# Second group norm, typed features and second convolution in one program, with the segment tables made inside it

**Trace summary.** One profiled execution on the slowest core, in us unless ns is written; L12 is line 12 of the kernel. 1 busy time (PEld: TensorE's weight loads), 2 busy tenths in 40 slices (PEclk: granted clock), 3 DMA queues, 4 the chain that ended last, 5 costly groups with the idle time before them and its releaser, 6 DMA issues. The chain is left out here.

```text
span 2869.5 us, 44288 instructions
## 1 busy us (share of the span) xinstructions
PE 2217.8 (77%) x9605; PEld 1412.0 (49%) x9605; DVE 2185.3 (76%) x7098; ACT 1348.6 (47%) x3211; POOL 1798.5 (63%) x1837
## 2 busy tenths in 40 slices
PE   7999766666777988888888668878887588878882
PEld 3555345433444544333333346656665466656661
DVE  8999678777765938888888837777778667777777
ACT  2777530000003445555555366666662556665653
POOL 1777377777771017777777157777774377777770
PEclk6999868888787999999999767888888778888886
DMA  2333233333333443333333144444442344444441
GB/s 82 88 83 92 83 94 105 105 105 105 105 104 101 153 137 103 103 103 103 104 103 104 54 145 131 137 138 130 138 131 60 108 131 139 131 138 130 138 113 45
DMA packets 157182, 315.74 MB, mean 110 GB/s; under 512 B 34429, under 2 KB 97129, under 8 KB 157033
## 3 DMA queue, kind: packets, MB, share of 16 engines
q0 software_dynamic: 84992, 221.88, 28.4%
q1 hardware_dynamic: 70272, 90.34, 9.3%
q10 hardware_dynamic: 1768, 1.83, 0.2%
HBM read 257.51 MB, written 56.23 MB: 109 GB/s over the span
## 5 line engine op out<-in xcount | busy, mean ns | idle before, releaser
L875 POOL DMA_INDIRECT a_rows<-feature_table,by_src_take x832 | 802.0, 964 | 474.7 <-issue 230.9
L1698 POOL DMA_INDIRECT p_rows<-node_table,by_dst_take x832 | 790.3, 950 | 370.7 <-issue 244.9
L931 PE MATMUL a_bank<-a_rows,a_hots 128*128 128x256 f32 x1664 | 586.6, 457 | 184.2 <-DMA a_rows<-feature_table,by_src_take 88.4
L1913 PE MATMUL p_bank<-p_rows,p_hots 128*128 128x272 f32 x1664 | 595.1, 499 | 74.1 <-DVE p_rows L1738 72.4
L1729 DVE TENSOR_TENSOR acc<-acc,p_bank 128x272 f32 x832 | 358.7, 431 | 247.0 <-issue 121.8
L931 PEld LDWEIGHTS a_bank<-a_rows,a_hots 128*128 128x128 f32 x1664 | 299.5, 214 | 433.8 <-issue 242.6
L1913 PEld LDWEIGHTS p_bank<-p_rows,p_hots 128*128 128x128 f32 x1664 | 366.5, 240 | 189.5 <-issue 81.6
L649 DVE TENSOR_TENSOR acc<-acc,a_bank 128x256 f32 x832 | 348.6, 419 | 89.3 <-PE a_bank L931 63.7
L626 DVE TENSOR_SCALAR a_hots<-col,by_src_local,weight 128x128 f32<-128x128 f32 x848 | 293.8, 348 | 96.0 <-issue 56.0
L1074 PE MATMUL f_py<-w_sb,f_ht 128*128 128x512 f32 (+1 forms) x800 | 322.9, 547 | 6.8 <-ACT f_ht L1042 6.8
L1738 DVE TENSOR_TENSOR p_rows<-p_rows,p_p_weights 128x512 f32<-128x512 f32 x416 | 277.1, 675 | 0.1
(11 more groups left out here) (409 smaller groups left out, 3367.4 us busy)
## 6 DMA issues: line engine op xcount, KB each, us to landing
feature_table<-f_y SPq DMA_DIRECT2D x50, 896.0 KB, 4.2
p_lists<-local_rows SPq DMA_DIRECT2D x52, 512.0 KB, 4.1
a_rows<-feature_table,by_src_take POOLq DMA_INDIRECT x832, 2.7
p_rows<-node_table,by_dst_take POOLq DMA_INDIRECT x832
node_table<-h SPq DMA_DIRECT2D x10, 660.0 KB, 3.4
w_sb<-in_L_gnn_conv_w SPq DMA_DIRECT2D x4, 896.0 KB, 8.9
sorted_codes<-code_i,dest POOLq DMA_INDIRECT x160
out<-x_sb SPq DMA_DIRECT2D x4, 640.0 KB
```

The costliest lines, as they stand in the source:

```text
L875: pool.indirect_dma_start(rows[:, c % RING, :], None, table, bass.IndirectOffsetOnAxis(ap=E.take[:, c:c + 1], axis=0)).then_inc(arrived[c ...
L931: pe.matmul(banks[u % len(banks)][:, 0:CH], hot[:, u % PAIR, :], rows[:, u, :], start=True, stop=True).then_inc(done, 1)
L1698: pool.indirect_dma_start(rows[:, c % SLOTS, 0:HROW], None, node_table, bass.IndirectOffsetOnAxis(ap=E.take[:, c:c + 1], axis=0)).then_inc ...
L1913: pe.matmul(banks[c % BANKS][:, 0:ACCW], hot[:, c % SLOTS, :], rows[:, c % SLOTS, :], start=True, stop=True).then_inc(summed, 1)
```

**Starting point.**

- time, median of 3 runs: 2874.42 us (2870.49 to 2875.58)
- profiled execution, its own time: 2871.25 us
- span of the profile: 2869.5 us
- busy share: PE, DVE, ACT, POOL: 77%, 76%, 47%, 63%
- gathers of both convolutions (L875): 832, 802.0 us busy, 964 ns each
- stores of the feature tables: 50 of 896 KB, 4.2 us from issue to landing

**Computes.**

```python
row, col = (edge_index[0], edge_index[1])      # src, dst
h = silu(dual_gn(x, batch_id, gn1_w, gn1_b))
h = graph_conv(h, row, col, edge_type, conv1_w)
h = silu(dual_gn(h, batch_id, gn2_w, gn2_b))
h = graph_conv(h, row, col, edge_type, conv2_w)
return h + x
...
def graph_conv(x, row, col, etype, W):
    idx = row * 7 + etype
    s = segment_sum(x[col], idx, N * 7)
    cnt = segment_sum(ones, idx, N * 7)
    return (s / maximum(cnt, 1)[:, None]).reshape(N, 7 * C) @ W
...
# attention, twice: softmax over the edges of each dst (and the node itself), then a weighted sum
e = leaky_relu(s[src] + d[dst]); alpha = segment_softmax(e, dst)
out = segment_sum(h[src] * alpha, dst) + b
```

**Change tried.** The second group norm, the second typed features and the second convolution become one program without barriers. It holds 64 gather buffers instead of 32, and GpSimd may fetch the first 64 chunks as soon as the blocks that their rows lie in are stored: `Needs` works out, for 16 sets of four chunks (j, j+17, j+34, j+51), the highest dst block among their rows, and the gathers of a set wait for so many stored blocks. The features use three store buffers instead of five, and the transposed input lies in `x_sb`, which is loaded again later. The ranking and moving of the edges by dst is gone: since the edges are sorted by dst, `Windows` writes their codes to HBM in order, reads for each chunk two rows of 128 around its first edge, shifts them into place on VectorE, and turns them, all during the features. The segment tables are made in a pause of VectorE, TensorE and ScalarE after 320 chunks of the convolution (`PAUSE` = 20 turns of 16), with the same operations as before; the store of the by-node lists, the attention weights' load and the second load of x are issued beside it.

```diff
-LAG = 4
 EXTRA = 48
+DEEP = 64
+WIDE_DEEP = 68
+SPANS_C = -(-CHUNKS // P)
...
+def hot_and_add(nc, S, E, v, own, hot, weight, accs, width, banks, hot_ready, added, done, beside=None, pause=None):
...
+    def turns(first_turn, last_turn):
+        with v.Fori(first_turn, last_turn) as i:
...
+    if pause:
+        turn, between = pause
+        turns(0, turn)
+        between()
+        turns(turn, CHUNKS // PAIR)
+    else:
+        turns(0, CHUNKS // PAIR)
...
-def group_norm(nc, S, sem, N, w_sb, conv_w, w_loaded):
...
-def typed_features(nc, S, sem, name, N, w_sb, w_loaded, table, move=None, rank=None):
+def typed_features(nc, S, sem, name, N, w_sb, w_loaded, table, E, counts, sorted_codes, scattered_i):
...
-    def prepare(self, nc, S, E, sem, name, local_rows, layers):
...
+class Windows:
...
+    def lay_out(self, v, S, step, p):
...
+    def bring(self, pool, edge_codes):
...
+        for k in range(SPANS_C):
+            for n, rows in enumerate((self.row_i, self.next_i)):
+                pool.indirect_dma_start(self.win[:, k, n * P:(n + 1) * P], None, edge_codes,
+                                        bass.IndirectOffsetOnAxis(ap=rows[:, k:k + 1], axis=0)).then_inc(self.brought, 16)
...
+    def slide(self, v, S, step):
...
+        step(v.tensor_copy(self.wf[:, :, :], self.win[:, :, :]))
+        for s in range(6, -1, -1):
+            by = 1 << s
+            width = P + by - 1
+            step(v.tensor_tensor(self.tmp[:, :, 0:width], self.wf[:, :, by:by + width], self.wf[:, :, 0:width], ALU.subtract))
+            for k in range(SPANS_C):
+                ins = v.scalar_tensor_tensor(self.wf[:, k, 0:width], self.tmp[:, k, 0:width], self.bits[:, s, k:k + 1], self.wf[:, k, 0:width], ALU.mult, ALU.add)
...
+class Needs:
...
+    def per_lanes(self, v, S, E):
+        step = Chain(v, self.own)
+        step(v.tensor_scalar(self.block_i[:, :], E.take[:, 0:WIDE_DEEP], 7, None, ALU.logical_shift_right))
+        step(v.tensor_copy(self.block[:, :], self.block_i[:, :]))
+        step(v.scalar_tensor_tensor(self.block[:, :], S.etype[:, 0:WIDE_DEEP], -float(BLOCKS), self.block[:, :], ALU.mult, ALU.add))
+        v.tensor_reduce(self.per_lane[:, :], self.block[:, :].rearrange("p (b j) -> p j b", j=G16 + 1)[:, 0:G16, :], AX.X, ALU.max).then_inc(self.spread, 1)
...
+def second_convolution(nc, S, E, D, M, layers, sem, name, gn_w, gn_b, conv_w, table, edge_codes, local_rows, acc, x, x_sb):
+    U, PAUSE = 3, 20
+    QUARTS = [(0, 512), (512, 512), (1024, 512), (1536, 256)]
+    NQ = len(QUARTS)
+    ROUND = [[c for c in range(j, DEEP, G16 + 1)] for j in range(G16)]
+    BETWEEN = range(G16, DEEP, G16 + 1)
+    acted, made, out, ready, passed = (sem(name + n) for n in ("acted", "made", "out", "ready", "passed"))
...
+                for b in range(BLOCKS + 1):
+                    if b < BLOCKS:
+                        sp.wait_ge(out, (b + 1) * NQ)
+                        sp.dma_start(out_rows[b * P:(b + 1) * P, :, :], y[b % U][:, :].rearrange("p (t c) -> p t c", t=TYPES)).then_inc(stored[b % U], 16)
+                    if b:
+                        sp.wait_ge(stored[(b - 1) % U], 16 * ((b - 1) // U + 1))
+                        sp.sem_inc(ready, 1)
+                D.store_lists(sp, local_rows)
...
+            @block.gpsimd
+            def _(pool):
+                def gather(c):
+                    pool.indirect_dma_start(rows[:, c % DEEP, :], None, table,
+                                            bass.IndirectOffsetOnAxis(ap=E.take[:, c:c + 1], axis=0)).then_inc(landed[c % DEEP], 16)
+                D.bring(pool, edge_codes)
+                pool.wait_ge(H.known, 1)
+                need = [pool.value_load(H.top_i[0:1, j:j + 1], min_val=1, max_val=BLOCKS) for j in range(G16)]
+                for j, row in enumerate(ROUND):
+                    pool.wait_ge(ready, need[j])
+                    pool.sem_inc(passed, 1)
+                    for c in row:
+                        gather(c)
+                pool.wait_ge(ready, BLOCKS)
+                for c in BETWEEN:
+                    gather(c)
+                for c in range(DEEP, CHUNKS):
+                    if c % GRP == 0:
+                        pool.wait_ge(done, c + GRP + RING - DEEP)
+                    gather(c)
+            @block.vector
...
+                D.count(v)
...
+                D.slide(v, S, step)
+                D.decode(v, S, step)
+                D.keep_places(v, step, banks[3], banks[0])
...
+                def pause():
+                    v.wait_ge(made, BLOCKS * NQ)
+                    v.wait_ge(ready, BLOCKS)
+                    v.memset(x_sb[:, BLOCKS - 1, :], 0.0).then_inc(blanked, 1)
+                    M.vector(v, S, D, layers)
+                hot_and_add(nc, S, E, v, name, hot, S.weight, [acc], CH, banks, hot_ready, added, done, pause=(PAUSE, pause))
...
+            @block.tensor
...
+                between = {0: [lambda: H.turn(pe, S, banks[0])], 1: [lambda: H.turn_back(pe, S, banks[0])],
+                           6: [lambda: D.sum_counts(pe, S, banks[1])], 8: [lambda: D.turn_firsts(pe, S, banks[1])],
+                           10: [lambda: D.sum_starts(pe, S, banks[2])], 20: [lambda: D.turn(pe, S, banks[3], banks[0])]}
...
+                    for part in between.get(b, ()):
+                        part()
+                pe.sem_inc(done, RING)
+                for c in range(CHUNKS):
+                    if c == PAUSE * PAIR:
+                        pe.wait_ge(out, BLOCKS * NQ)
+                        M.tensor(pe, S, D)
+                    pe.wait_ge(hot_ready, c + 1)
+                    pe.wait_ge(added, c + 1)
+                    pe.wait_ge(landed[c % DEEP], 16 * (c // DEEP + 1))
+                    pe.matmul(banks[c % len(banks)][:, 0:CH], hot[:, c % PAIR, :], rows[:, c % DEEP, :], start=True, stop=True).then_inc(done, 1)
...
-                    gather_and_add(nc, S, by_src, sem, "a0_", feature_table, acc, 0, counts=counts)
...
-                        group_norm(nc, S, sem, N, w_sb, L0_gnn_conv2_w, w_loaded)
-                        typed_features(nc, S, sem, "f1_", N, w_sb, w_loaded, feature_table, rank=(by_dst, attention_payload(S)))
-                with Semaphores(nc) as sem:
-                    gather_and_add(nc, S, by_src, sem, "a1_", feature_table, acc, 1, other=by_dst)
...
+                    first_convolution(nc, S, by_src, sem, "a0_", feature_table, acc, counts)
+            with Semaphores(nc) as sem:
+                second_convolution(nc, S, by_src, by_dst, M, layers, sem, "a1_", L0_gnn_gn2_w, L0_gnn_gn2_b, L0_gnn_conv2_w,
+                                   feature_table, edge_codes, local_rows, acc, x, x_sb)
...
-                M.prepare(nc, S, by_dst, sem, "seg_", local_rows, layers)
```

More of the change, by code:

```diff
@@ L136, in __init__, with blocks, sb, scratch @@
         self.take = sb("take", [P, CHUNKS], INT32)
-    def scratch(self, nc, ctx, name, in_order):
+    def blocks(self, nc, ctx, name):
+        def sb(n, shape, dt=FP32):
+            return ctx.enter_context(nc.sbuf_tensor(name + n, shape, dt))
+        self.block_of = sb("block_of", [P, CHUNKS + EXTRA])
+        self.block_hot = sb("block_hot", [32, CHUNKS], BF16)
+        self.local_b = sb("local_b", [P, CHUNKS + EXTRA], BF16)
+    def scratch(self, nc, ctx, name):
         def sb(n, shape, dt=FP32):
@@ L144, in scratch @@
         self.pos = sb("pos", [P, CPAD])
[L145 to L150, removed]
+        self.lane, self.chunk = (sb(n, [P, CPAD]) for n in ("lane", "chunk"))
     def counters(self, nc, ctx, name):
@@ L170, in buffers @@
         self.p_hi, self.p_lo = (ctx.enter_context(nc.psum_tensor(name + n, [P, 512], FP32)) for n in ("p_hi", "p_lo"))
[L172 to L231, removed]
@@ L292, in place_of @@
         step(v.tensor_copy(S.dest[:, :], pos))
[L294 to L298, removed]
     def spread_column(self, v, S, c, slot):
@@ L631, in hot_and_add @@
             onehot(u, u)
[L632 to L640, removed]
-                if hot:
[L642 to L645, removed]
-                v.wait_ge(added, first + (len(banks) + u + 1 - len(accs)))
-                part = accs[u % len(accs)][:, bass.ds(at[GRP * h + u], width)]
-                v.tensor_tensor(part, part, banks[u % len(banks)][:, 0:width], ALU.add).then_inc(added, 1)
+    def turns(first_turn, last_turn):
+        with v.Fori(first_turn, last_turn) as i:
+            for h in range(2):
+                first = i * PAIR + GRP * h
+                if hot:
+                    v.wait_ge(done, first + RING)
+                if h == 0:
+                    v.load(regs, E.acc_at[0:1, bass.ds(i * PAIR, PAIR)])
+                    at = [v.snap(r, min_val=0, max_val=(BLOCKS - 1) * ACCW) for r in regs]
+                for u in range(GRP):
+                    if hot:
+                        onehot(first + (GRP + u), GRP * (1 - h) + u)
+                    if beside:
+                        beside(i, GRP * h + u)
```

(155 more changed lines are left out.)

571 lines of the change are left out of this document (314 added, 257 removed).

**Outcome.** Change in run time: -1.0%.

| | before | after |
|---|---|---|
| time, median | 2875.0 us (2870.49 to 2879.94) | 2844.85 us (2842.34 to 2849.51) |
| ratio to before | | 0.9897, interval 0.9876 to 0.9918 |
| span of the profile | 2869.5 us | 2844.0 us |

The change took about 30 us off, some 1.0%, and the interval lies clear of no change. The forecast was 2834 us, so the time is within the range. First, the groups by line of the kernel after, 860 to 1640 us; the gathers answer to those of the earlier trace rows.

A forecast was written before the change was run, and what follows sets the result against it. GpSimd's issue of 416 gathers, at least 520 us, was taken to bound the second convolution. Gains of 8 + 32 + 4 less 4 made 40 us, giving 2834 us, range 2795 to 2860.

The forecast's parts named there:

- Early gathers: Second convolution: its 64 early gathers would not start during the features; overlap, another 80 us off, got one chance in eight.
- The ring: Second convolution's gathers: 64 buffers remove GpSimd's 14.6 us of waits on TensorE, counted as a gain of 8 us.
- The tail: Behind the convolution's last add: 33 us of decode, barrier and segments, of which about 32 are gained with one barrier left.
- The pause: Segment work inside the convolution: nearly hidden behind GpSimd's gathers, charged 4 us because TensorE may get a lower clock.
- Two barriers ahead: Ahead of the second convolution's gathers: two barriers fall away, saving 4 us.
- The strongest danger: Second convolution: TensorE at half clock needs about 1.34 us a chunk, becomes the bound and exposes the pause, about 2890 us.

**Why the prediction was right in sum, and where its steps missed.**

The prediction was 2834 us in a range of 2795 to 2860; the median was 2844.85, 30.2 us below before, where 40 had been forecast. It was a sum of four terms, on the reading that GpSimd's chain of 416 gathers sets the end of the second convolution and that none of them starts earlier. That reading held; the deeper ring got its size for a wrong reason, and the other three terms came out less favourable than forecast, the barriers ahead of the gathers by most.

**The main cause.** What makes the kernel faster is work that moved off the path behind that chain. Before, 31.8 us lay between the last add of the convolution and the next stage: decoding the by-node lists, a barrier, and the segment tables. After, 4.3 us do. The segment work now runs for 25.6 us in a pause of the other engines during which GpSimd goes on gathering. With the pause put behind the last chunk and everything else kept, the kernel was 18 to 20 us slower (ratio to before 0.9967 instead of 0.9897), and the stretch from the last gather of the first convolution to the first of the attention gave back 16.1 of its 29.4 us. The other 13.3 are about 6 us where the decode stood, which no run put back, and 9.1 us by which the gathers themselves became shorter, less 1.7 us lost ahead of them.

**Early gathers: right.** The prediction read from the placement that every set of four chunks needs the last feature block, so that the 64 early gathers would not start under the features. After, the first gather stands at 1059.16 us (1060.70 before), behind a wait for a stored block. Counted over the input, each of the 16 sets needs the 25th and last block. With the edges loaded in 16 pieces, so that neighbours in dst share a chunk, 48 gathers went out under the features and the time fell to 2797.87 us. So gathering ahead is worth 59.3 us in the stretch around the convolution, and the order of the edges closed it off.

**The ring: right size, wrong cause.** The prediction gave 8 us to the deeper ring, 64 gather buffers instead of 32, reading "PE a_bank 14.6" in the idle time ahead of the gathers as waits that a deeper ring removes. That step failed. With 32 buffers the kernel took 2846.86 us, no different from 64. The idle time between gathers was 126.4 us before and 126.5 with the segments made last; the label had only taken over part of the 0.30 us that stand between any two gathers. That 9.1 us were gained where 8 were forecast is luck. What became shorter were the gathers, 968 to 946 ns, because VectorE no longer runs the by-node moving beside them. Two operations of that kind put back for each chunk, with nothing more for TensorE and ScalarE, raised the mean from 960 to 1000 ns and the time to 2858.52 us (ratio to before 0.9948 instead of 0.9897). That is more than the 22 ns to be explained, so the cause is shown and its size is not. Load on TensorE and ScalarE is an unlikely second cause: in the attention passes before, with TensorE busy for 81% and ScalarE for 62% of the time (80% and 54% in the convolution), gathers took 950 ns.

**The tail: 32 forecast, 27.4 measured.** The work behind the last add went nearly as reckoned (33 us forecast, 31.8 measured); the step that was mis-sized is the barrier that remains, taken as about 1 us. The barriers before had left VectorE idle for 0.74 and 0.78 us; this one is 4.3.

**The pause: 4 us charged, 5.8 measured, in another place.** The charge was for TensorE at a lower clock not catching up with the gathers after the pause. It did catch up: the last add ended 4.1 us behind the start of the last gather, before and after. The loss was at GpSimd, whose gathers beside VectorE's long operations took up to 4.51 us instead of 0.95. With the segments made last no gather was longer than 1.1 us, and the chain fell from 524.8 to 518.9 us. The Trainium skill, "SBUF — State Buffer", section "Who interferes with whom", says that VectorE's operations in a two-port mode contend with GpSimd for a shared pair of ports, that those with two SBUF inputs contend with a GpSimd instruction that reads SBUF, and that whichever issues second blocks until the first has finished. The trace agrees: the gather of 4.51 us began inside the operation of 3.58 us, whose two inputs both lie in SBUF, and ended 0.13 us behind the next operation of VectorE, of 1.88 us. In the three other kernels with the same pause one gather (5.11 to 5.35 us) begins and ends at the same two places. That the ports are the reason is the page's; no run here varied them.

**Two barriers ahead: 4 us forecast, a loss of 1.3 measured, the largest miss.** The prediction let two barriers fall away, between the norm and the features and between the features and the gathers, and no run shows its price of 4 us for them. From the last gather of the first convolution to the first feature matmul the change saved 1.0 us (27.2 to 26.3), and from the end of the last feature matmul to the first gather 0.8 (6.1 to 5.3). The features between became 3.0 us longer (153.0 to 156.0), a cost that the prediction put at nothing. TensorE had no gap there in either kernel, so no wait for one of the three store buffers is in it. What it has more are small matmuls between the feature blocks, for the by-node lists and for the needs: 15 with 3.6 us of busy time, where four with 0.7 us stood.

The terms as measured, 9.1 + 27.4 - 5.8 - 1.3, make 29.4 us, where 40 had been forecast.

**The strongest danger: did not come.** The prediction's way to a slower kernel was TensorE at half clock, estimated at 1.34 us a chunk and thus slower than a gather. TensorE's granted clock did fall to 0.50 and 0.53 in parts of the convolution, and a chunk then took 1.12 us against 0.67 at a granted clock of 1.00. That is under the 1.25 us of a gather, so GpSimd stayed the bound; the estimate was too high.

One thing stays open: the attention stages, which the change does not touch, took 1201.5 us from the first gather to the end in the profile before and 1208.3 after. They took 1203.5 with the segments last, 1205.8 with more VectorE work, 1212.3 with 32 buffers and 1212.1 with the edges in pieces. Each of the two chains of 416 gathers in them took 520 to 522 us in all six kernels; the spread lies between the two chains (81 to 89 us) and behind the second (76 to 89). No run tells what is behind it. So the two profiles differ by only 25.5 us: 29.4 around the convolution and 2.8 ahead of it, less 6.7 here.

**What to carry to other kernels.**

Where one engine's serial issue sets the pace, work of the others that stands behind a barrier can be put into a pause beside that chain; it hides as long as the issuing engine has buffers to go on with and the rest can catch up in what remains. Work that is moved into an earlier stage is not free there: 11 more small matmuls, 2.9 us of busy time, went into a stage in which TensorE had no gap, and it became 3.0 us longer. Prefetching past a producer is worth as much as the consumer's order allows: ask which part of the producer's output the first consumers need before paying for buffers, since here the order of the edges decided over 59 us and the depth of the ring over none. When idle time is labelled with an engine, compare the total idle time and the mean of one operation between two kernels before believing that removing that engine's wait will pay.

**What the runs showed of the hardware.**

- A gather that GpSimd issues (0.95 us) is drawn out by VectorE's operations beside it: to 4.51 us by operations of 3.58 and 1.88 us (5.11 to 5.35 in the three other kernels with the same pause), and to a mean of 1.00 us by pairs of compares on 128x128 and 128x416 fp16 elements.
- The barrier behind the joined stage left VectorE idle for 4.3 us (3.9 to 5.4 in the three other kernels with the same pause), where those before had left 0.74 and 0.78 us.
- A chunk's two matmul records took 1.12 us of TensorE at a granted clock of 0.53 and 0.67 at 1.00.
- Gathers of 128 KB a chunk beside stores of 896 KB ran at 223 GB/s together, and the feature stage did not become longer (161.5 us against 161.3).
